# A mixture-of-experts kernel on one core: the last unit's layers 2 and 3 run in two pieces of 256 columns, and each piece takes the final chain by itself

## The chip, the cores and the metric

One core of a Trainium2 chip. The metric is the device time of one execution in microseconds (us); several executions are timed, and their median is given. Engines are called by the profile's names: PE is TensorE (PEld its weight loads), DVE is VectorE, ACT is ScalarE, POOL is GpSimd, SP is SyncE, which here only issues DMAs.

## What is computed

1024 tokens of 128 features go through eight experts of three layers each. A gate picks two experts for each token, and their outputs are summed with the gate's weights. The sum is cut to bf16, divided by a scale, rounded to an 8-bit float, multiplied by a 128x128 matrix, and added to the input with a bias.

```python
gate = xn @ wg_W + wg_b + (genre_embed @ gg_W + gg_b)
topk_w, topk_i = jax.lax.top_k(jax.nn.softmax(gate, axis=-1), 2)
cw = jnp.sum(jax.nn.one_hot(topk_i, E) * topk_w[..., None], axis=-2)
h1 = relu(einsum('bsh,ehm->bsem', x, W1) + b1)
h2 = relu(einsum('bsem,emn->bsen', h1, W2) + b2)
out_e = einsum('bsen,enh->bseh', h2, W3) + b3
cond = einsum('bseh,bse->bsh', out_e, cw).astype(bf16)
x_q = (cond.astype(f32) / s_in).astype(float8_e4m3fn)
y = (x_q @ k_q) * (s_in * s_k)
return x + (y.astype(bf16) + bias)
```

## The kernel before

The work is cut into 16 **units**: one expert on one half (512 tokens, the columns of every tile). `place(u)` gives a unit's expert and half; the last four units, 12 to 15, are experts 6 and 7 on half 0, then experts 6 and 7 on half 1, so that half 0 is done two units early. All matmuls of the experts are float32 numbers split in a high and a low part (`_hi`, `_lo`), so each product is three matmuls (`products`, L822): high weights by high data, low weights by high data, high weights by low data.

For each unit PE runs layer 1 into the PSUM banks `z1` (two banks, one for each 128 of the 256 hidden features), layer 2 into `z2`, and layer 3 into `o_ps[u % 2]`. ACT applies bias and relu. For the last two units (`late_relu2`, L467) it writes both the rounded `h2_hi` (L475) and the whole `h2` (L476) from PSUM, feature block by feature block, and DVE subtracts them into `h2_lo` (`late_h2_low`, L676). Layer 3 of these units (`late_layer3`) waits for one feature block at a time. DVE then multiplies `o_ps` by the gate's weight (`mix`, L685) and adds to `total`.

The order on each engine is the order in which the code is written. An engine whose next instruction waits on a semaphore does nothing behind it.

At the end come the **final chains**. Half 0 goes through in one piece of 512 columns: `cond_out` (L752), on ACT a scaled copy `q_a` (L540), on DVE the quotient `q_v` (L707), its exponent `q_m` (L710) and the rounder `q_r` (L713), on POOL `q_s` (L425) and `cond_q` (L427), on ACT the mark for not-a-number `nan_q` (L534). PE multiplies by `k_q` (L954 and L957, pairs on 128 tokens) into `misc[0]`, ACT writes `y_bf` (L552), POOL adds bias and input (L432, L433), and SP stores.

Half 1 goes through the same steps in two pieces of 256 columns, `PIECES[1]` and `PIECES[2]`, with q_s, cond_q and the last two adds on DVE (L790, L791, L797, L798). Both pieces start together, after layer 3 of unit 15 is done: `by_turns` runs a stage for the first piece, then for the second, then the next stage. On ACT the order after the last relu is: the mark of half 0, the two scaled copies (L546), the two marks, and then the three y_bf in the order of `PIECES`:

```python
for h, c0, c1, n in PIECES[1:]:
    act.wait_ge(piece_chain[n - 1], MIXED)
    act.activation(q_a[:, h, c0:c1], ...)
for piece in PIECES[1:]:
    nan_marks(*piece)
for h, c0, c1, n in PIECES:
    act.wait_ge(y_ps[h], n)
    act.activation(y_bf[:, h, c0:c1], ...)
```

PE takes the matmuls of the final stage in the order of `PIECES` too, behind layer 3 of unit 15.

Of the kernel before, what the change touches and what calls it, by code (L numbers as in the profile page):

```python
# [35 lines left out]
P = 128  # L36
# [10 lines left out]
def adaln_ffn(nc, x, cond, rms_w, wg_W, wg_b, gg_W, gg_b, W1, b1, W2, b2, W3, b3,  # L47
              ffn_kernel, input_scale, kernel_scale, ffn_bias, out):
    B, S, H = x.shape
    E, _, M = W1.shape  # L50
# [30 lines left out]
    with ExitStack() as ctx:  # L81
# [3 lines left out]
        def sem(name):  # L85
            return ctx.enter_context(nc.semaphore(name))
# [8 lines left out]
        w_hi = [sb("w1_hi", [P, 2, 1, M], F32R), sb("w2_hi", [P, 2, MT, M], F32R), sb("w3_hi", [P, 2, MT, H], F32R)]  # L95
# [340 lines left out]
        def _(act):  # L436
            def high_part(l, expert, nth, slot):

                act.wait_ge(w_loaded[l][slot], nth * 16)
                if expert >= 2:  # L440

                    used, per_expert = ((z1_ready, 2 * MT), (z2_ready, 2 * MT), (l3_done, 2))[l]
                    act.wait_ge(used, (expert - 1) * per_expert)
                act.activation(w_hi[l][:, slot, :, :], w_raw[l][:, slot, :, :], ACT.Copy).then_inc(w_hi_ready[l], 1)  # L444
# [22 lines left out]
            def late_relu2(u):  # L467

                expert, _, _, slot = place(u)
                act.wait_ge(l3_done, u - 1)  # L470
                act.wait_ge(h2_lo_ready, min(u - 1, U - 2))
                for m in range(MT):
                    act.wait_ge(z2_ready, u * 2 + (m + 1))
                    bias = bias_cols[:, 1, expert, m:m + 1]
                    act.activation(h2_hi[:, slot, m, :], z2[m][:, :], ACT.Relu, bias=bias).then_inc(late_hi_ready, 1)  # L475
                    act.activation(h2[:, slot, m, :], z2[m][:, :], ACT.Relu, bias=bias).then_inc(h2_ready, 1)  # L476

            high_part(0, 0, 1, 0)
            for h in range(2):
                act.wait_ge(xT_ready, h + 1)  # L480
# [50 lines left out]
            def nan_marks(h, c0, c1, n):  # L531

                act.wait_ge(qv_ready if h == 0 else piece_chain[n - 1], 1 if h == 0 else QUOTIENT)
                act.activation(nan_q[:, h, c0:c1], q_v[:, h, c0:c1], ACT.Copy, scale=BF16_OVERFLOW).then_inc(nan_ready[h], 1)  # L534
# [3 lines left out]
            act.wait_ge(scales_ready, 2)  # L538
            act.wait_ge(cond_ready, 1)
            act.activation(q_a[:, 0, :], cond_out[:, 0, :], ACT.Copy, scale=inv_lo[:, 0:1]).then_inc(qa_ready, 1)  # L540
            late_relu2(U - 1)

            nan_marks(*PIECES[0])
            for h, c0, c1, n in PIECES[1:]:
                act.wait_ge(piece_chain[n - 1], MIXED)
                act.activation(q_a[:, h, c0:c1], cond_out[:, h, c0:c1], ACT.Copy, scale=inv_lo[:, 0:1])\  # L546
                    .then_inc(piece_chain[n - 1], 1)
            for piece in PIECES[1:]:
                nan_marks(*piece)
            for h, c0, c1, n in PIECES:  # L550
                act.wait_ge(y_ps[h], n)
                act.activation(y_bf[:, h, c0:c1], y_bank[h, c0][:, 0:c1 - c0], ACT.Copy, scale=s_both[:, 0:1])\  # L552
                    .then_inc(y_bf_ready[h], 1)

        @block.vector
        def _(dve):
# [114 lines left out]
            def late_h2_low(u, m):  # L671

                slot, n = place(u)[3], (u - (U - 2)) * MT + m + 1
                dve.wait_ge(late_hi_ready, n)
                dve.wait_ge(h2_ready, u * 2 + m + 1)
                dve.tensor_tensor(h2_lo[:, slot, m, :], h2[:, slot, m, :], h2_hi[:, slot, m, :].bitcast(F32),  # L676
                                  ALU.subtract).then_inc(late_lo_ready, 1)
# [28 lines left out]
            def quotient(a, v_lo, v, c):  # L706
                return dve.scalar_tensor_tensor(v, a, inv_hi[:, c:c + 1].bitcast(F32), v_lo, ALU.mult, ALU.add)  # L707

            def exponent(v, m):
                return dve.tensor_scalar(m, v.bitcast(I32), EXPONENT_BITS, None, ALU.bitwise_and)  # L710

            def rounder(m, r):
                return dve.tensor_scalar(r, m.bitcast(F32), F8_LEAST_NORMAL, F8_ROUNDER, ALU.max, ALU.mult)  # L713
# [44 lines left out]
            quotient(cond_out[:, 0, :], q_a[:, 0, :], q_v[:, 0, :], 0).then_inc(qv_ready, 1)  # L758
            dve.wait_ge(qv_ready, 1)
            exponent(q_v[:, 0, :], q_m[:, 0, :]).then_inc(qm_ready, 1)  # L760
            late_h2_low(U - 1, 0)
            dve.wait_ge(qm_ready, 1)
            rounder(q_m[:, 0, :], q_r[:, 0, :]).then_inc(qr_ready, 1)
            late_h2_low(U - 1, 1)
            mix(U - 2)
            dve.wait_ge(summed, U - 3)
            dve.tensor_tensor(total[:, 1, :], total[:, 1, :], weighted[:, 0, :], ALU.add).then_inc(summed, 1)  # L767

            ends = PIECES[1:]
            done = [0] * len(ends)  # L770

            def by_turns(stage):

                for n, (_, c0, c1, _) in enumerate(ends):
                    if done[n]:
                        dve.wait_ge(piece_chain[n], done[n])
                    stage(slice(c0, c1)).then_inc(piece_chain[n], 1)
                    done[n] += 1

            dve.wait_ge(l3_done, U)  # L780
            dve.wait_ge(summed, U - 2)
            last_mix = cw_bc[:, E - 1, N:2 * N]
            by_turns(lambda c: dve.tensor_tensor(q_a[:, 1, c], o_ps[1][:, c], last_mix[:, c], ALU.mult))
            by_turns(lambda c: dve.tensor_tensor(cond_out[:, 1, c], q_a[:, 1, c], total[:, 1, c], ALU.add))
            for n in range(len(ends)):
                done[n] += 1
            by_turns(lambda c: quotient(cond_out[:, 1, c], q_a[:, 1, c], q_v[:, 1, c], 0))
            by_turns(lambda c: exponent(q_v[:, 1, c], q_m[:, 1, c]))
            by_turns(lambda c: rounder(q_m[:, 1, c], q_r[:, 1, c]))
            by_turns(lambda c: dve.tensor_tensor(q_s[:, 1, c], q_v[:, 1, c], q_r[:, 1, c], ALU.add))  # L790
            by_turns(lambda c: dve.tensor_tensor(cond_q[:, 1, c], q_s[:, 1, c], q_r[:, 1, c], ALU.subtract))  # L791

            dve.wait_ge(ffn_bias_loaded, 16)
            for h, c0, c1, n in PIECES[1:]:
# [6 lines left out]
        def _(pe):  # L801
# [13 lines left out]
            def products(bank, parts, start, stop, lo_sem=None, lo_count=0):  # L815

                n, passes = 0, 3 * len(parts)
                for wh, wl, mh, ml in parts:
                    for a, b in ((wh, mh), (wl, mh), (wh, ml)):
                        if lo_sem is not None and n == 2:  # L820
                            pe.wait_ge(lo_sem, lo_count)
                        last = pe.matmul(bank, a, b, start=start and n == 0, stop=stop and n == passes - 1)  # L822
                        n += 1
                return last
# [12 lines left out]
            def layer2(u):  # L837
                expert, w_slot, _, slot = place(u)
                if opens_expert(u):
                    pe.wait_ge(w_lo_ready[1], expert + 1)  # L840
                pe.wait_ge(h1_lo_ready, u + 1)
                for m in range(MT):
                    wait(pe, h2_ready, u * 2 + (m - 1))
                    cols = slice(m * P, (m + 1) * P)
                    products(z2[m][:, :], [(w_hi[1][:, w_slot, k, cols], w_lo[1][:, w_slot, k, cols],
                                            h1_hi[:, slot, k, :], h1_lo[:, slot, k, :]) for k in range(MT)],
                             True, True).then_inc(z2_ready, 1)
# [32 lines left out]
            def late_layer3(u):  # L880

                _, w_slot, _, slot = place(u)
                pe.wait_ge(mixed, u - 1)
                for k in range(MT):
                    pe.wait_ge(late_lo_ready, (u - (U - 2)) * MT + k + 1)
                    last = products(o_ps[slot][:, :], [(w_hi[2][:, w_slot, k, :], w_lo[2][:, w_slot, k, :],
                                                        h2_hi[:, slot, k, :], h2_lo[:, slot, k, :])], k == 0, k == MT - 1)
                last.then_inc(l3_done, 1)
# [93 lines left out]
```

## Time and profile before

| | |
|---|---|
| time, median of 3 runs | 120.19 us (119.78 to 120.3) |
| time of the profiled execution | 119.86 us |
| its span, first to last instruction | 118.0 us |
| PE busy | 103.3 us (88%) |
| DVE busy | 100.4 us (85%) |
| ACT busy | 79.2 us (67%) |
| POOL busy | 50.8 us (43%) |

The span is what the trace covers; 1.86 us lie around it. Times in the trace are counted from the span's start. The shares are means over the whole span: from about 104 us on PE is mostly idle, and the final chains fill the rest, so the end of the trace is read by itself. In the timeline a row has the start, the duration and the engine of an instruction, and in brackets the idle time ahead of it with what ended it. In the chain of waits a row has the start, the length and the work that the end of the kernel hung on.

### The profile page before, as it was taken

To read this page: it belongs to the slowest core of one execution; us is meant where nothing else is said; L and a number is where in the kernel's file an instruction comes from. 1 tells how busy PE (TensorE), PEld (TensorE's weight loads), DVE (VectorE), ACT (ScalarE), POOL (GpSimd) and SP (SyncE) were. 2 spreads that over 40 slices of the span, in tenths; PEclk is the share of its full clock that TensorE was granted. 3 is DMA by queue.
4 is the path that set the end of the run, shared out by engine and by line. 5 is a ranking of instruction groups with operands and counts; after the bars stand their busy time and mean duration, and the time that the engine had idled before them with its cause. 6 is when DMAs were issued, how large, how long until landed. Compare 5 with 4: busy or idle time off the path is not lost.

```text
span 118.0 us, 1467 instructions
## 1 busy us (share of the span) xinstructions
PE 103.3 (88%) x443; PEld 78.9 (67%) x443; DVE 100.4 (85%) x147; ACT 79.2 (67%) x125; POOL 50.8 (43%) x70
## 2 busy tenths in 40 slices
PE   6899999996499999999999999999999999955030
PEld 2575788883368888888888888788878888822020
DVE  1576899999996989899989988997999798899972
ACT  4367869999660778595968786868677587740730
POOL 7756989998704026214440624080411200063180
PEclk9999999999999999999999999999999999999555
DMA  3575210217989900500140032001000000000004
GB/s 124 141 220 136 87 36 6 89 23 183 331 294 415 391 27 0 178 0 6 47 131 0 0 97 81 0 0 44 6 0 0 0 0 0 0 0 3 0 0 178
DMA packets 8487, 9.65 MB, mean 82 GB/s; under 512 B 1640, under 2 KB 7064, under 8 KB 8480
## 3 DMA queue, kind: packets, MB, share of 16 engines
q1 hardware_dynamic: 8352, 9.57, 25.1%
q8 instruction: 3, 0.05, 0.2%
q14 instruction: 4, 0.03, 0.1%
q0 software_dynamic: 128, 0.00, 0.1%
HBM read 9.01 MB, written 0.56 MB: 81 GB/s over the span
## 4 chain that ended last, share of the span: by engine, by line
PE 65%; DVE 22%; issue 4%; DMA 3%; ACT 3%; SPq 1%; DVEq 0%; ACTq 0%
PE z L822 45%; PE o_ps L822 17%; DVE h_lo L609 4%; DMA x_tok<-in_x_dram 3%; DVE h_lo L660 2%; DVE x_tok L798 1%; DVE weighted L685 1%; DVE chosen L646 1%; ACT h_hi L475 1%; DVE by_expert L704 1%; ACT h L476 1%; PE misc L812 1%; DVE total L767 1%; DVE k_nan L722 1%; DVE q_v L707 1%
## 5 line engine op out<-in xcount | busy, mean ns | idle before, releaser
L354 POOL TENSOR_TENSOR w_lo<-w_raw,w_hi 128x256 fp32r<-128x256 f32 (+1 forms) x23 | 28.6, 1255 | 46.4 <-ACT w_hi L444 46.4
L452 ACT ACTIVATE h<-z,bias_cols 128x512 f32<-128x512 f32 x32 | 20.9, 687 | 14.7 <-PE z L822 14.7
L822 PE MATMUL z<-h_hi,w_hi 128*128 128x512 f32 x56 | 22.2, 396 | 2.2 <-DVE h_lo L609 2.2
L660 DVE TENSOR_TENSOR h_lo<-h,h_hi 128x1024 fp32r<-128x1024 f32 x14 | 23.6, 1687 | 0.4
L464 ACT ACTIVATE h<-z,bias_cols 128x512 f32<-128x512 f32 x28 | 18.8, 680 | 7.6 <-PE z L822 6.4
L822 PE MATMUL z<-h_lo,w_hi 128*128 128x512 f32 x56 | 22.1, 395 | 0.0
L822 PE MATMUL z<-h_hi,w_lo 128*128 128x512 f32 x56 | 22.0, 394 | 0.0
L609 DVE TENSOR_TENSOR h_lo<-h,h_hi 128x1024 fp32r<-128x1024 f32 x16 | 20.3, 1269 | 1.1 <-ACT h_hi L456 1.0
L456 ACT ACTIVATE h_hi<-h 128x1024 fp32r<-128x1024 f32 x16 | 17.0, 1060 | 0.5
L822 PE MATMUL o_ps<-h_hi,w_hi 128*128 128x512 f32 x32 | 13.0, 406 | 1.4 <-DVE h_lo L676 1.4
L822 PEld LDWEIGHTS z<-h_hi,w_hi 128*128 128x128 f32 x56 | 10.5, 188 | 4.9 <-DVE h_lo L609 2.6
L822 PE MATMUL z<-x_hi,w_hi 128*128 128x512 f32 x32 | 13.3, 414 | 0.4 <-POOL w_lo L354 0.4
L822 PE MATMUL z<-x_hi,w_lo 128*128 128x512 f32 x32 | 13.0, 407 | 0.0
L822 PE MATMUL z<-x_lo,w_hi 128*128 128x512 f32 x32 | 13.0, 405 | 0.0
L668 DVE CAST h_hi<-h 128x1024 fp32r<-128x1024 f32 x12 | 8.9, 739 | 4.5 <-ACT h L464 3.5
L822 PE MATMUL o_ps<-h_lo,w_hi 128*128 128x512 f32 x32 | 12.7, 396 | 0.0
L822 PE MATMUL o_ps<-h_hi,w_lo 128*128 128x512 f32 x32 | 12.6, 394 | 0.0
L822 PEld LDWEIGHTS z<-h_lo,w_hi 128*128 128x128 f32 x56 | 10.5, 188 | 2.5
L822 PEld LDWEIGHTS z<-h_hi,w_lo 128*128 128x128 f32 x56 | 10.5, 188 | 2.5
L444 ACT ACTIVATE w_hi<-w_raw 128x256 fp32r<-128x256 f32 (+1 forms) x24 | 11.0, 478 | 1.6 <-DMA w_raw<-in_L_cond_W_dram 1.6
L685 DVE TENSOR_TENSOR weighted<-o_ps,cw_bc 128x512 f32<-128x512 f32 x15 | 10.2, 679 | 0.5 <-PE o_ps L822 0.5
L822 PEld LDWEIGHTS o_ps<-h_hi,w_hi 128*128 128x128 f32 x32 | 6.0, 188 | 3.9 <-DVE h_lo L676 1.7
(148 smaller groups left out, 146.6 us busy)
## 6 DMA issues: line engine op xcount, KB each, us to landing
cw_bc<-cw_by_expert SPq DMA_DIRECT2D x8, 512.0 KB, 5.8
w_raw<-in_L_cond_W_dram SPq DMA_DIRECT2D x16, 128.0 KB, 2.2
w_raw<-in_L_cond_W_dram SPq DMA_DIRECT2D x8, 256.0 KB, 2.9
x_tok<-in_x_dram SPq DMA_DIRECT2D x2, 256.0 KB, 3.0
out_dram<-x_tok SPq DMA_DIRECT2D x1, 256.0 KB, 2.0
out_dram<-x_tok SPq DMA_DIRECT2D x2, 128.0 KB, 2.0
bias_rows<-in_L_cond_b_dram SPq DMA_DIRECT2D x2, 8.0 KB, 2.9
k_raw<-in_L_ffn_kernel_dram SPq DMA_DIRECT2D x1, 32.0 KB, 2.9
```

Source lines behind the costliest of these rows:

```text
L354: pool.tensor_tensor(w_lo[l][:, slot, :, :], w_raw[l][:, slot, :, :], w_hi[l][:, slot, :, :].bitcast(F32), ALU.subtract).then_inc(w_lo_rea ...
L444: act.activation(w_hi[l][:, slot, :, :], w_raw[l][:, slot, :, :], ACT.Copy).then_inc(w_hi_ready[l], 1)
L452: act.activation(h1[:, slot, m, :], z1[m][:, :], ACT.Relu, bias=bias_cols[:, 0, expert, m:m + 1])\
L456: act.activation(h1_hi[:, slot, :, :], h1[:, slot, :, :], ACT.Copy).then_inc(h1_hi_ready, 1)
L464: act.activation(h2[:, slot, m, :], z2[m][:, :], ACT.Relu, bias=bias_cols[:, 1, expert, m:m + 1])\
L475: act.activation(h2_hi[:, slot, m, :], z2[m][:, :], ACT.Relu, bias=bias).then_inc(late_hi_ready, 1)
L476: act.activation(h2[:, slot, m, :], z2[m][:, :], ACT.Relu, bias=bias).then_inc(h2_ready, 1)
L609: dve.tensor_tensor(h1_lo[:, slot, :, :], h1[:, slot, :, :], h1_hi[:, slot, :, :].bitcast(F32), ALU.subtract).then_inc(h1_lo_ready, 1)
L660: dve.tensor_tensor(h2_lo[:, slot, :, :], h2[:, slot, :, :], h2_hi[:, slot, :, :].bitcast(F32), ALU.subtract)\
L668: dve.tensor_copy(h2_hi[:, slot, :, :], h2[:, slot, :, :]).then_inc(h2_hi_ready, 1)
L685: dve.tensor_tensor(weighted[:, slot, :], o_ps[slot][:, :], cw_bc[:, expert, half * N:(half + 1) * N], ALU.mult).then_inc(mixed, 1)
L822: last = pe.matmul(bank, a, b, start=start and n == 0, stop=stop and n == passes - 1)
```

## The change

Layer 2 and layer 3 of unit 15 are cut into two pieces of 256 columns, the same as the pieces of the final chain. Piece 0 goes through banks `z2` and `o_ps[1]`, piece 1 through `z1` and `misc[1]`. PE's order becomes: layer 2 of piece 0, layer 3 of unit 14, layer 2 of piece 1, layer 3 of piece 0, layer 3 of piece 1. ACT's relu and DVE's low part run on a piece and a feature block at a time. On DVE the final chain is no longer by turns: most of piece 0's chain stands ahead of piece 1's. On ACT the y_bf of half 0 moves ahead of the scaled copies of half 1. Line numbers in the diff's rows below are those of the changed code.

```diff
+        last_z2 = [z2, z1]
+        last_o = [o_ps[1], misc[1]]
...
+            def last_relu2(piece):
+                expert, _, _, slot = place(U - 1)
+                cols = slice(*PIECES[1 + piece][1:3])
+                act.wait_ge(l3_done, U - 2)
+                act.wait_ge(h2_lo_ready, U - 2)
+                for m in range(MT):
+                    act.wait_ge(last_z2_ready, piece * MT + m + 1)
+                    bias = bias_cols[:, 1, expert, m:m + 1]
+                    act.activation(h2_hi[:, slot, m, cols], last_z2[piece][m][:, cols], ACT.Relu, bias=bias).then_inc(last_hi_ready, 1)
+                    act.activation(h2[:, slot, m, cols], last_z2[piece][m][:, cols], ACT.Relu, bias=bias).then_inc(last_h2_ready, 1)
...
-            late_relu2(U - 1)
-
+            last_relu2(0)
             nan_marks(*PIECES[0])
-            for h, c0, c1, n in PIECES[1:]:
+            last_relu2(1)
...
-            for piece in PIECES[1:]:
-                nan_marks(*piece)
-            for h, c0, c1, n in PIECES:
-                act.wait_ge(y_ps[h], n)
...
+            to_bf16(*PIECES[0])
+            scaled_low(*PIECES[1])
+            nan_marks(*PIECES[1])
+            scaled_low(*PIECES[2])
+            nan_marks(*PIECES[2])
+            to_bf16(*PIECES[1])
+            to_bf16(*PIECES[2])
...
-            late_h2_low(U - 1, 0)
             dve.wait_ge(qm_ready, 1)
             rounder(q_m[:, 0, :], q_r[:, 0, :]).then_inc(qr_ready, 1)
-            late_h2_low(U - 1, 1)
...
+            last_h2_low(0, 0)
+            last_h2_low(0, 1)
             mix(U - 2)
             dve.wait_ge(summed, U - 3)
             dve.tensor_tensor(total[:, 1, :], total[:, 1, :], weighted[:, 0, :], ALU.add).then_inc(summed, 1)
...
+            last_h2_low(1, 0)
+            piece_mix(0)
+            last_h2_low(1, 1)
+            piece_quotient(0)
+            piece_exponent(0)
+            piece_rounder(0)
+            piece_mix(1)
+            piece_round(0)
+            piece_quotient(1)
+            piece_exponent(1)
+            piece_rounder(1)
+            piece_round(1)
...
-            layer2(U - 1)
...
+            last_layer2(0)
             late_layer3(U - 2)
-            late_layer3(U - 1)
+            last_layer2(1)
+            last_layer3(0)
+            last_layer3(1)
```

`piece_mix` is the two instructions L814 (by the gate's weight, from PSUM) and L815 (plus `total`), `piece_round` is q_s and cond_q, `to_bf16` is the y_bf of a piece with its wait for PE, `scaled_low` the scaled copy. The quotient of a piece waits for its scaled copy, as before.

The first place is ACT, from the last relu on. Before, where L546 is the scaled copy of a piece of half 1, L534 the mark, and L552 the y_bf:

```order
L475 ACTIVATE h_hi<-z_1,bias_cols 128x512 [waits z2_ready]
L476 ACTIVATE h<-z_1,bias_cols 128x512
L534 ACTIVATE nan_q<-q_v 128x512 [waits qv_ready]
L546 ACTIVATE q_a<-cond_out,inv_lo 128x256 [waits piece_chain0]
L546 ACTIVATE q_a<-cond_out,inv_lo 128x256 [waits piece_chain1]
L534 ACTIVATE nan_q<-q_v 128x256 [waits piece_chain0]
L534 ACTIVATE nan_q<-q_v 128x256 [waits piece_chain1]
L552 ACTIVATE y_bf<-misc,s_both 128x512 [waits y_ps0]
L552 ACTIVATE y_bf<-z_0,s_both 128x256 [waits y_ps1]
```

And now, where L494 and L495 are the two relus of a piece, L553 the mark, L567 the y_bf and L573 the scaled copy:

```order
L553 ACTIVATE nan_q<-q_v 128x512 [waits qv_ready]
L494 ACTIVATE h_hi<-z_0,bias_cols 128x256 [waits last_z2_ready,h2_lo_ready,l3_done]
L495 ACTIVATE h<-z_0,bias_cols 128x256
L494 ACTIVATE h_hi<-z_1,bias_cols 128x256 [waits last_z2_ready]
L495 ACTIVATE h<-z_1,bias_cols 128x256
L567 ACTIVATE y_bf<-misc,s_both 128x512 [waits y_ps0]
L573 ACTIVATE q_a<-cond_out,inv_lo 128x256 [waits piece_chain0]
L553 ACTIVATE nan_q<-q_v 128x256 [waits piece_chain0]
L573 ACTIVATE q_a<-cond_out,inv_lo 128x256 [waits piece_chain1]
```

The y_bf of half 0, with its wait for PE (y_ps0), has moved from behind both scaled copies to ahead of the first.

The second place is DVE, from half 0's rounder to the last cond_q. Now, where L798 is the low part of h2, L714 `mix`, L835 the add to `total`, L736, L739 and L742 quotient, exponent and rounder:

```order
L742 TENSOR_SCALAR q_r<-q_m 128x512 [waits qm_ready]
L798 TENSOR_TENSOR h_lo<-h,h_hi 128x256 [waits last_h2_ready,last_hi_ready] x2
L714 TENSOR_TENSOR weighted<-o_ps,cw_bc 128x512 [waits summed,cw_bc_loaded6,l3_done]
L835 TENSOR_TENSOR total<-total,weighted 128x512 [waits summed,mixed]
L798 TENSOR_TENSOR h_lo<-h,h_hi 128x256 [waits last_h2_ready,last_hi_ready]
L814 TENSOR_TENSOR q_a<-o_ps,cw_bc 128x256 [waits summed,last_l3_done]
L815 TENSOR_TENSOR cond_out<-q_a,total 128x256 [waits piece_chain0]
L798 TENSOR_TENSOR h_lo<-h,h_hi 128x256 [waits last_h2_ready,last_hi_ready]
L736 SCALAR_TENSOR_TENSOR q_v<-cond_out,inv_hi,q_a 128x256 [waits piece_chain0]
L739 TENSOR_SCALAR q_m<-q_v 128x256 [waits piece_chain0]
L742 TENSOR_SCALAR q_r<-q_m 128x256 [waits piece_chain0]
L814 TENSOR_TENSOR q_a<-misc,cw_bc 128x256 [waits summed,last_l3_done]
```

Before, the low parts of unit 15 were two of 512 columns ahead of `mix`. Now the two of piece 1 stand behind the add to `total`, the last of them just ahead of piece 0's quotient.

The third place is PE, from the last product of layer 3 on piece 1 to the first of the final stage. Now, where L878 is `products`:

```order
L878 MATMUL misc<-h_hi,w_hi 128x256 [waits last_lo_ready,mixed]
L878 MATMUL misc<-h_hi,w_lo 128x256
L878 MATMUL misc<-h_lo,w_hi 128x256
L878 MATMUL misc<-h_hi,w_hi 128x256 [waits last_lo_ready]
L878 MATMUL misc<-h_hi,w_lo 128x256
L878 MATMUL misc<-h_lo,w_hi 128x256
L1035 MATMUL misc<-zeros,nan_q 128x128 [waits nan_ready0,warm_ready,k_q_ready]
L1038 MATMUL misc<-k_q,cond_q 128x128 [waits cond_q_ready]
```

Half 0's final matmuls stood behind all of unit 15's layer 3 before, and still do; the last three of these now wait for the low part that DVE does just ahead of piece 0's quotient.

## Rows read from the trace of the kernel before

**Rows 1.** Chain of waits, end of the kernel: start us, us, what.
```profile
106.66 1.07 DVE total L767
...
108.94 0.52 ACT q_a L546
...
109.48 0.89 DVE q_v L707 x2
...
113.71 1.33 DVE x_tok L798
...
115.27 0.42 DVE x_tok L798
```

**Rows 2.** Timeline of DVE, 102 to 106 us.
```profile
102.75 0.43 DVE L710 TENSOR_SCALAR q_m<-q_v 128x512 int32<-128x512 int32 x1
103.09 0.68 DVE L676 TENSOR_TENSOR h_lo<-h,h_hi 128x512 fp32r<-128x512 f32 x1
103.70 0.42 DVE L713 TENSOR_SCALAR q_r<-q_m 128x512 f32<-128x512 f32 x1
104.23 1.79 DVE L676 TENSOR_TENSOR h_lo<-h,h_hi 128x512 fp32r<-128x512 f32 x1
```

**Rows 3.** Timeline of POOL, at 21.6 us and from 104 us to its end.
```profile
21.56 1.07 POOL L399 TENSOR_TENSOR k_v<-k_v,k_a 128x128 f32<-128x128 f32 x1
...
104.19 1.28 POOL L425 TENSOR_TENSOR q_s<-q_v,q_r 128x512 f32<-128x512 f32 x1 [9.57 <-DVE q_r L713]
105.55 1.62 POOL L427 TENSOR_TENSOR cond_q<-q_s,q_r 128x512 bf16<-128x512 f32 x1
111.54 1.99 POOL L432 TENSOR_TENSOR y_bf<-y_bf,bias_bc 128x512 bf16<-128x512 bf16 x1 [4.37 <-ACT y_bf L552]
113.60 1.15 POOL L433 TENSOR_TENSOR x_tok<-x_tok,y_bf 128x512 f32<-128x512 f32 x1
```

**Rows 4.** Timeline of DVE, beside two of those POOL instructions.
```profile
22.24 1.47 DVE L609 TENSOR_TENSOR h_lo<-h,h_hi 128x1024 fp32r<-128x1024 f32 x1
...
111.76 0.75 DVE L791 TENSOR_TENSOR cond_q<-q_s,q_r 128x256 bf16<-128x256 f32 x2
```

**Rows 5.** Timeline of ACT, 101 to 104 us.
```profile
101.72 0.67 ACT L475 ACTIVATE h_hi<-z,bias_cols 128x512 fp32r<-128x512 f32 x1
...
103.44 0.70 ACT L476 ACTIVATE h<-z,bias_cols 128x512 f32<-128x512 f32 x1
```

**Rows 6.** Timeline of PE and its weight loads, 99 to 113 us.
```profile
99.38 0.40 PE L822 MATMUL z<-h_hi,w_hi 128*128 128x512 f32 x1
...
101.95 0.39 PE L822 MATMUL z<-h_lo,w_hi 128*128 128x512 f32 x1
...
104.00 0.19 PEld L822 LDWEIGHTS o_ps<-h_hi,w_lo 128*128 128x128 f32 x1
...
106.65 0.40 PE L822 MATMUL o_ps<-h_lo,w_hi 128*128 128x512 f32 x1
...
107.29 0.22 PE L954 MATMUL misc<-zeros,nan_q 128*128 128x128 bf16 x1
...
107.57 0.22 PE L957 MATMUL misc<-k_q,cond_q 128*128 128x128 bf16 x1
...
112.43 0.31 PE L957 MATMUL z<-k_q,cond_q 128*128 128x128 bf16 x1
...
112.86 0.31 PE L957 MATMUL z<-k_q,cond_q 128*128 128x128 bf16 x1
```

**Rows 7.** Busy time by stretch: stretch, length, PE, PEld, DVE, ACT, POOL, clock, DMA.
```profile
108.50:109.00 0.50, 0.00 (x0) 0.00 (x0) 0.50 (x3) 0.06 (x1) 0.00 (x0) 0.91 0.00 0
```

**Rows 8.** Groups by line and form, DVE, 92 to 118 us: busy us, mean ns, idle.
```profile
L707 DVE SCALAR_TENSOR_TENSOR q_v<-cond_out,inv_hi,q_a 128x256 f32<-128x256 bf16 x2 | 0.9, 484 | 0.2 <-ACT q_a L546 0.2
L790 DVE TENSOR_TENSOR q_s<-q_v,q_r 128x256 f32<-128x256 f32 x2 | 0.8, 419 | 0.0
...
L710 DVE TENSOR_SCALAR q_m<-q_v 128x256 int32<-128x256 int32 x2 | 0.5, 289 | 0.0
```

More of the change, by code:

```diff
@@ L246, in adaln_ffn @@
         late_lo_ready = sem("late_lo_ready")
+        last_z2_ready = sem("last_z2_ready")
+        last_hi_ready = sem("last_hi_ready")
+        last_h2_ready = sem("last_h2_ready")
+        last_lo_ready = sem("last_lo_ready")
+        last_l3_done = sem("last_l3_done")
         dve_chain = sem("dve_chain")
@@ L540, in _, with to_bf16, scaled_low @@
             act.activation(q_a[:, 0, :], cond_out[:, 0, :], ACT.Copy, scale=inv_lo[:, 0:1]).then_inc(qa_ready, 1)
-            late_relu2(U - 1)
+            last_relu2(0)
             nan_marks(*PIECES[0])
-            for h, c0, c1, n in PIECES[1:]:
+            last_relu2(1)
+            def to_bf16(h, c0, c1, n):
+                act.wait_ge(y_ps[h], n)
+                act.activation(y_bf[:, h, c0:c1], y_bank[h, c0][:, 0:c1 - c0], ACT.Copy, scale=s_both[:, 0:1])\
+                    .then_inc(y_bf_ready[h], 1)
+            def scaled_low(h, c0, c1, n):
                 act.wait_ge(piece_chain[n - 1], MIXED)
@@ L547, in _ @@
                     .then_inc(piece_chain[n - 1], 1)
-            for piece in PIECES[1:]:
-                nan_marks(*piece)
-            for h, c0, c1, n in PIECES:
-                act.wait_ge(y_ps[h], n)
-                act.activation(y_bf[:, h, c0:c1], y_bank[h, c0][:, 0:c1 - c0], ACT.Copy, scale=s_both[:, 0:1])\
-                    .then_inc(y_bf_ready[h], 1)
+            to_bf16(*PIECES[0])
[5 more added lines that the diff above has]
+            to_bf16(*PIECES[2])
         @block.vector
@@ L760, in _, with last_h2_low, on_piece, piece_mix @@
             exponent(q_v[:, 0, :], q_m[:, 0, :]).then_inc(qm_ready, 1)
-            late_h2_low(U - 1, 0)
             dve.wait_ge(qm_ready, 1)
             rounder(q_m[:, 0, :], q_r[:, 0, :]).then_inc(qr_ready, 1)
-            late_h2_low(U - 1, 1)
+            def last_h2_low(piece, m):
+                slot, cols, n = place(U - 1)[3], slice(*PIECES[1 + piece][1:3]), piece * MT + m + 1
+                dve.wait_ge(last_hi_ready, n)
+                dve.wait_ge(last_h2_ready, n)
+                dve.tensor_tensor(h2_lo[:, slot, m, cols], h2[:, slot, m, cols], h2_hi[:, slot, m, cols].bitcast(F32),
+                                  ALU.subtract).then_inc(last_lo_ready, 1)
+            done = [0, 0]
+            def on_piece(piece, stage):
+                if done[piece]:
+                    dve.wait_ge(piece_chain[piece], done[piece])
+                stage(slice(*PIECES[1 + piece][1:3])).then_inc(piece_chain[piece], 1)
+                done[piece] += 1
+            def piece_mix(piece):
+                last_mix = cw_bc[:, E - 1, N:2 * N]
+                dve.wait_ge(last_l3_done, piece + 1)
+                dve.wait_ge(summed, U - 2)
+                on_piece(piece, lambda c: dve.tensor_tensor(q_a[:, 1, c], last_o[piece][:, c], last_mix[:, c], ALU.mult))
+                on_piece(piece, lambda c: dve.tensor_tensor(cond_out[:, 1, c], q_a[:, 1, c], total[:, 1, c], ALU.add))
+                done[piece] += 1
+            def piece_quotient(piece):
+                on_piece(piece, lambda c: quotient(cond_out[:, 1, c], q_a[:, 1, c], q_v[:, 1, c], 0))
+            def piece_exponent(piece):
+                on_piece(piece, lambda c: exponent(q_v[:, 1, c], q_m[:, 1, c]))
+            def piece_rounder(piece):
+                on_piece(piece, lambda c: rounder(q_m[:, 1, c], q_r[:, 1, c]))
+            def piece_round(piece):
+                on_piece(piece, lambda c: dve.tensor_tensor(q_s[:, 1, c], q_v[:, 1, c], q_r[:, 1, c], ALU.add))
+                on_piece(piece, lambda c: dve.tensor_tensor(cond_q[:, 1, c], q_s[:, 1, c], q_r[:, 1, c], ALU.subtract))
+            last_h2_low(0, 0)
+            last_h2_low(0, 1)
             mix(U - 2)
@@ L767, in _ @@
             dve.tensor_tensor(total[:, 1, :], total[:, 1, :], weighted[:, 0, :], ALU.add).then_inc(summed, 1)
[L769 to L791, printed above, removed]
+            last_h2_low(1, 0)
[10 more added lines that the diff above has]
+            piece_round(1)
             dve.wait_ge(ffn_bias_loaded, 16)
@@ L941, in _, with last_layer2, last_layer3 @@
                     layer3(s - 1)
-            layer2(U - 1)
+            def last_layer2(piece):
+                expert, w_slot, _, slot = place(U - 1)
+                cols = slice(*PIECES[1 + piece][1:3])
+                pe.wait_ge(h1_lo_ready, U)
+                for m in range(MT):
+                    if piece == 0:
+                        pe.wait_ge(h2_ready, (U - 1) * MT + m - 1)
+                    of = slice(m * P, (m + 1) * P)
+                    products(last_z2[piece][m][:, cols], [(w_hi[1][:, w_slot, k, of], w_lo[1][:, w_slot, k, of],
+                                               h1_hi[:, slot, k, cols], h1_lo[:, slot, k, cols]) for k in range(MT)],
+                             True, True).then_inc(last_z2_ready, 1)
+            def last_layer3(piece):
+                _, w_slot, _, slot = place(U - 1)
+                cols = slice(*PIECES[1 + piece][1:3])
+                pe.wait_ge(mixed, U - 2)
+                for k in range(MT):
+                    pe.wait_ge(last_lo_ready, piece * MT + k + 1)
+                    last = products(last_o[piece][:, cols], [(w_hi[2][:, w_slot, k, :], w_lo[2][:, w_slot, k, :],
+                                                           h2_hi[:, slot, k, cols], h2_lo[:, slot, k, cols])],
+                                    k == 0, k == MT - 1)
+                last.then_inc(last_l3_done, 1)
+            last_layer2(0)
             late_layer3(U - 2)
-            late_layer3(U - 1)
+            last_layer2(1)
+            last_layer3(0)
+            last_layer3(1)
             pe.wait_ge(k_q_ready, 1)
```

## The prediction

> **What bounds the kernel now.** I read the chain of waits first. Until 102 us it is PE's matmuls; from there it goes ACT, DVE, ACT, DVE, PE, ACT, DVE, and the rows of interest begin with the add to `total`, which ends at 107.73 [rows 1]. Then both pieces of half 1 wait for their scaled copy on ACT (108.94), the first quotient starts at 109.48, and the last add to x ends at 115.69 [rows 1]. So the end is DVE's, and two things count: when piece 0's quotient starts, and how long DVE takes from there.
>
> Then the timelines of DVE and POOL side by side, for durations that are too long. A low part of 512 columns took 0.68 us, the next one 1.79 [rows 2]. POOL's L425 ran from 104.19 to 105.47 [rows 3]; the long low part ended at 106.02, 0.55 after. L427 ended at 107.17 [rows 3] and the add to `total`, 1.07 long [rows 1], 0.56 after. L433 ended at 114.75 [rows 3], and the 256-column add to x that took 1.33 instead of 0.42 [rows 1] ended 0.29 after. The reader is to see one pattern: a DVE instruction with both inputs in SBUF stands still while POOL runs such a one, and needs 0.55 (512 columns) or 0.29 (256) more. It holds the other way too: POOL's small L399 took 1.07, to 22.63, because DVE was in a low part when it came, and L609, which DVE had issued right behind (22.24), took 1.47 and so let POOL pass first [rows 3, 4]. They take turns.
>
> **What changes upstream.** Half 0's rounder now stands ahead of unit 15's low parts. It waits for nothing but the exponent, which ends at 103.18, so at 0.42 it runs to 103.63 [rows 2], and POOL's L425 comes 0.07 later, as from 104.12 to 104.19 [rows 2, 3]. By then DVE is in piece 0's first low part (0.42 as L790 [rows 8], to 103.97). POOL's turn: 1.15, what L433 took with nothing ahead of it [rows 3], to 105.12. The second low part ends 0.29 later, 105.41. `mix` of unit 14 reads PSUM and isn't held: to 106.02. POOL's L427 takes 105.41 to 106.56, so the add to `total` ends at 107.11, 0.62 earlier than now. Behind it: low part (0.34 without a dependence, half of two in 0.75 less overlap [rows 4]), the product (0.35), the dependent add (0.03 + 0.42), the second low part (0.34): DVE is through at 108.58.
>
> ACT's relus cost nothing here. Four of 512 columns start 0.57 apart, 101.72 to 103.44 [rows 5]; the first four are now half as wide and end before 103.4, and piece 1's four, behind the mark of half 0, end near 105.3, ahead of DVE's 107.0. PE's 36 matmuls of 256 columns for 18 of 512: at 512 columns the twelve from 99.38 to 101.95 start 0.234 apart [rows 6]. No 256-column row exists: half is 0.117, a whole weight load 0.19 [rows 6]. I take 0.126, since at 512 a start costs 0.02 over the streaming, and it matters little: 0.19 would end piece 1's layer 2 near 105.4, its relus near 106, still before DVE's 107.0. Only the last three matmuls below are on the path, 0.2 us.
>
> **The wait that the change adds.** Piece 0's quotient needs its scaled copy, and on ACT that copy is now queued behind half 0's y_bf, which waits for PE. PE does half 0's final matmuls behind layer 3 of piece 1, which waits for DVE's last low part, at 108.58. So DVE waits for a loop through PE and ACT that starts with its own last instruction. Its length: the third matmul of such a group starts 0.63 after the low part (106.02 to 106.65 [rows 2, 6]); at 256 columns 0.42, so 109.00. The first of eight bf16 matmuls follows at 109.13. They start 0.056 apart at full clock (107.29 to 107.57, five steps) or 0.107 at half (112.43 to 112.86, four), and end 0.22 or 0.31 after the start [rows 6]: 109.74 or 110.19. Then y_bf, 0.57 to the next start on ACT [rows 5], and the copy, 0.52 [rows 1], with some hundredths between: the quotient starts at **110.9 or 111.3**, not 109.48. The granted clock fell to half just before 109.0 now [rows 7], 1.2 us after PE's last matmul; in the change PE has done less since 104 by then, so I take the half: **+1.9 us**. This stall is 2.4 to 2.8 us of idle DVE, where there was 0.2 [rows 8]. Behind the same wait ACT holds both copies and both marks, so piece 1 can't go ahead either.
>
> **The chain behind it.** Now, by turns, the second piece fills the gap between dependent steps: from the first quotient to the last cond_q 3.03 us (109.48 to 112.51 [rows 1, 4]). In the change a step waits for the one ahead (0.03 and the whole duration), and product and add of piece 1 come in between: 0.48 and 0.29 twice each for quotient and exponent, the rounder like the exponent, 0.42 for each of the six with two inputs [rows 8], 4.67 in all with the gaps, less the overlaps where a step depends on nothing. Behind the last cond_q it was 3.18 (to 115.69), of which POOL's hold 0.91 and piece 0's two adds that stood ahead; now piece 0's adds are out of the way while PE and ACT do piece 1, and it is 1.9: PE 0.58, ACT 0.5, two dependent adds 0.8. Together 6.57 for 6.21: **+0.36**.
>
> POOL's L433 moves: L432 follows y_bf, about 0.3 ahead of the quotient, and takes 1.99 [rows 3], so L433 falls into DVE's round of piece 0. It holds q_s until 1.15 are over: **+1.1**. Before, its hold is already in the 3.18, so this isn't counted twice; bounds are 0 and 1.15.
>
> The rest costs nothing. PE's banks `z1` and `misc[1]` have been read long before; ACT's four and DVE's one more instruction are in the sums above; SP's last store starts with the last add, as now, 2.3 us before the end of the span.
>
> **Sum:** 119.86 for the profiled execution + 1.9 + 0.36 + 1.1 = **123.2 us**. The median of the three runs is 0.33 above that execution; the range takes this in. At full clock and with L433 in a gap it would be 121.6.
>
> L432 itself: while it was recorded, 111.54 to 113.53, DVE's two cond_q took 0.75 as ever [rows 3, 4], so I let it hold nothing. The Trainium skill, SBUF — State Buffer, Who interferes with whom, says that a VectorE instruction with two SBUF inputs contends with a GpSimd instruction that reads SBUF, and that the later of the two is blocked outright. By that rule L432 holds DVE as well; the trace agrees at L425, L427 and L433, and not at L432.
>
> **Rivals.** (1) L432 holds too. It would start 0.3 ahead of piece 0's quotient, which then waits 1.7, and L433 takes the next turn from the exponent: 2.65 of holds instead of 1.1, so 124.7. For it: the three other POOL instructions. Against it: the unheld cond_q. This is what the rule of the Trainium skill above would make of it. (2) Not slower: the holds upstream vanish. If L425 and L427 fall where DVE reads PSUM, the low part loses no 1.1 and the add to `total` no 0.5; DVE is through at 107.1, the quotient starts at 109.5 as now, and without L433's hold only the 0.36 is left: 120.2, no change. It decides from 107.2 on; for over 0.5% faster DVE would have to be through by 106.2. Against it: POOL comes 0.07 after the rounder, in the middle of two low parts. (3) The loop exists but runs at full clock and L433 falls in a gap: 121.6.
>
> **Chances.** Forecast, with neighbours from 122.3 to 124: 0.57; (1) 0.14; (3), or some of the holds gone, 121 to 122.3: 0.17; (2) 0.08; faster, if the loop doesn't form or PE gets to half 0 sooner: 0.04. The range, 121.2 to 124.7, leaves out (2), faster, and the ends of (1) and (3). About 0.5% is what a measurement of this kernel can tell from no change: faster 0.04, same 0.08, slower 0.88.
>
> **What would show it.** In the changed profile: DVE idle for over 2 us ahead of piece 0's quotient, put down to ACT's scaled copy; ahead of that copy ACT's y_bf of half 0, waiting for PE; the add to `total` ending near 107.1 with long DVE rows beside L425 and L427; a long row beside L433; from the first quotient to the last cond_q near 5.8. The prediction is wrong if the quotient starts before 110, if no idle time of DVE stands there, or if PE's layer 3 of piece 1 is done long before DVE's second low part ends.

## The result, and the profile after

| | before | changed |
|---|---|---|
| first series, median | 120.13 us (119.78 to 120.3, 4 runs) | 124.21 us (122.51 to 124.98, 4 runs) |
| second series, median | 119.81 us (118.7 to 120.15, 7 runs) | 124.17 us (123.3 to 124.81, 4 runs) |

The ratio is 1.031 (95% interval 1.021 to 1.041) in the first series and 1.037 (1.029 to 1.046) in the second. The change makes the kernel slower by 3 to 4%. Executions over 1.5% above the fastest of their kernel are left out of the ratios but not of the medians, and the first trace is of one of these.

Each series left a trace of the changed kernel. DVE's instructions ahead of the change are the same in all kernels here, yet in twelve traces the product of unit 13's `mix` starts anywhere from 98.65 to 100.39 us. So I count from there to the end of the last add to x, and call that **the stretch**. It is 16.11 us in the kernel before (99.58 to 115.69). The forecast column is the prediction's sum, 16.11 + 1.9 + 0.36 + 1.1 us, laid out over the parts.

| part of the stretch | before | forecast | second trace | first trace |
|---|---|---|---|---|
| to the end of the add to `total` | 8.15 | 7.53 | 7.50 | 7.49 |
| from there to piece 0's quotient | 1.75 | 4.27 | 3.81 | 4.56 |
| quotient to the last cond_q's end | 3.03 | 5.77 | 6.18 | 6.18 |
| from there to the last add's end | 3.18 | 1.90 | 1.86 | 1.86 |
| sum | 16.11 | 19.47 | 19.35 | 20.09 |

First the timeline of DVE in the second trace of the changed kernel, the rows that answer to [rows 1, 2]:

```profile
103.95 1.84 DVE L798 TENSOR_TENSOR h_lo<-h,h_hi 128x256 fp32r<-128x256 f32 x2
...
106.43 1.05 DVE L835 TENSOR_TENSOR total<-total,weighted 128x512 f32<-128x512 f32 x1
...
108.52 0.42 DVE L798 TENSOR_TENSOR h_lo<-h,h_hi 128x256 fp32r<-128x256 f32 x1
111.29 1.15 DVE L736 SCALAR_TENSOR_TENSOR q_v<-cond_out,inv_hi,q_a 128x256 f32<-128x256 bf16 x1 [2.35 <-ACT q_a L573]
112.47 1.13 DVE L739 TENSOR_SCALAR q_m<-q_v 128x256 int32<-128x256 int32 x1
...
117.05 0.42 DVE L829 TENSOR_TENSOR cond_q<-q_s,q_r 128x256 bf16<-128x256 f32 x1
...
118.91 0.42 DVE L854 TENSOR_TENSOR x_tok<-x_tok,y_bf 128x256 f32<-128x256 f32 x1
```

The bracket on the quotient is the reading that matters: 2.35 us in which DVE does nothing, ended by ACT's scaled copy. Behind it are two rows that are too long, 1.15 where the quotient needs 0.48 and 1.13 where the exponent needs 0.29 [rows 8]. Then ACT in the same trace:

```profile
105.13 0.51 ACT L495 ACTIVATE h<-z,bias_cols 128x256 f32<-128x256 f32 x1
110.17 0.69 ACT L567 ACTIVATE y_bf<-misc,s_both 128x512 bf16<-128x512 f32 x1 [4.53 <-PE misc L1038]
110.76 0.49 ACT L573 ACTIVATE q_a<-cond_out,inv_lo 128x256 f32<-128x256 bf16 x1
```

ACT is idle for 4.53 us, ended by PE, with the scaled copy queued behind y_bf all that time; its input had been there since 108.61. PE in the same trace, and its clock:

```profile
109.00 0.39 PE L878 MATMUL misc<-h_hi,w_hi 128*128 128x256 f32 x1 [0.45 <-DVE h_lo L798]
109.22 0.28 PE L878 MATMUL misc<-h_hi,w_lo 128*128 128x256 f32 x1
109.34 0.28 PE L878 MATMUL misc<-h_lo,w_hi 128*128 128x256 f32 x1
109.46 0.23 PE L1035 MATMUL misc<-zeros,nan_q 128*128 128x128 bf16 x1
...
109.86 0.27 PE L1038 MATMUL misc<-k_q,cond_q 128*128 128x128 bf16 x1
```

```profile
109.00:110.00 1.00, 1.00 (x11) 0.86 (x11) 0.00 (x0) 0.00 (x0) 0.00 (x0) 0.95 0.03 8
110.00:111.00 1.00, 0.13 (x2) 0.00 (x0) 0.00 (x0) 0.83 (x2) 0.00 (x0) 0.50 0.00 0
```

So the loop is there, and it can be read off: DVE's low part (to 108.94), PE (109.00 to 110.13), ACT's y_bf and copy (to 111.25), DVE's quotient. Here the clock (the column before the last two) stayed full until 109.90, when PE's part of the loop was nearly done. In the first trace it fell near 108.9, ahead of the loop, and the bracket is longer:

```profile
112.17 1.15 DVE L736 SCALAR_TENSOR_TENSOR q_v<-cond_out,inv_hi,q_a 128x256 f32<-128x256 bf16 x1 [3.10 <-ACT q_a L573]
```

Last, POOL in the second trace, against [rows 3]:

```profile
104.12 1.39 POOL L432 TENSOR_TENSOR q_s<-q_v,q_r 128x512 f32<-128x512 f32 x1 [9.10 <-DVE q_r L742]
105.59 1.34 POOL L434 TENSOR_TENSOR cond_q<-q_s,q_r 128x512 bf16<-128x512 f32 x1
111.00 1.15 POOL L439 TENSOR_TENSOR y_bf<-y_bf,bias_bc 128x512 bf16<-128x512 bf16 x1 [4.07 <-ACT y_bf L567]
112.23 1.21 POOL L440 TENSOR_TENSOR x_tok<-x_tok,y_bf 128x512 f32<-128x512 f32 x1
```

L439, the add of the bias, takes 1.15 where the same add was recorded at 1.99 (L432 of the code before). It ends at 112.15, and the quotient 0.29 later; L440 ends at 113.44, and the exponent 0.16 later.

### The profile page after: what moved, and what is told of

The parts are those of the page before. It is cut to its first block, busy times and chain, and to the rows that moved or that the text cites. A ratio compares the mean times of both kernels' runs of the same rounds, so it can differ in the third digit from the quotient of the medians.

```text
span 122.4 us, 1514 instructions
## 1 busy us (share of the span) xinstructions
PE 105.2 (86%) x461; PEld 80.8 (66%) x461; DVE 101.9 (83%) x149; ACT 79.9 (65%) x129; POOL 48.8 (40%) x70
## 4 chain that ended last, share of the span: by engine, by line
PE 65%; DVE 23%; issue 4%; DMA 3%; ACT 3%; SPq 1%; DVEq 0%; ACTq 0%
PE z L878 43%; PE o_ps L878 16%; DVE h_lo L638 4%; DMA x_tok<-in_x_dram 3%; DVE h_lo L689 2%; DVE h_lo L798 2%; DVE q_v L736 1%; DVE q_m L739 1%; DVE k_a L757 1%; DVE chosen L675 1%; DVE weighted L714 1%; DVE by_expert L733 1%; ACT y_bf L567 1%; PE misc L868 1%; DVE k_nan L751 1%
## 5 line engine op out<-in xcount | busy, mean ns | idle before, releaser
L361 POOL TENSOR_TENSOR w_lo<-w_raw,w_hi 128x256 fp32r<-128x256 f32 (+1 forms) x23 | 27.5, 1208 | 48.5 <-ACT w_hi L451 48.5
L878 PE MATMUL z<-h_hi,w_hi 128*128 128x512 f32 (+1 forms) x60 | 22.9, 381 | 2.7 <-DVE h_lo L638 2.7
L878 PE MATMUL z<-h_lo,w_hi 128*128 128x512 f32 (+1 forms) x60 | 22.8, 380 | 0.0
L878 PE MATMUL z<-h_hi,w_lo 128*128 128x512 f32 (+1 forms) x60 | 22.7, 379 | 0.0
L878 PEld LDWEIGHTS z<-h_hi,w_hi 128*128 128x128 f32 x60 | 11.3, 188 | 5.4 <-DVE h_lo L638 3.2
L878 PE MATMUL z<-x_hi,w_hi 128*128 128x512 f32 x32 | 13.3, 415 | 0.4 <-POOL w_lo L361 0.4
L878 PE MATMUL o_ps<-h_hi,w_hi 128*128 128x512 f32 (+1 forms) x32 | 12.9, 402 | 0.8 <-DVE h_lo L798 0.7
L878 PE MATMUL z<-x_hi,w_lo 128*128 128x512 f32 x32 | 13.0, 407 | 0.0
L878 PE MATMUL z<-x_lo,w_hi 128*128 128x512 f32 x32 | 13.0, 406 | 0.0
L878 PEld LDWEIGHTS z<-h_hi,w_lo 128*128 128x128 f32 x60 | 11.3, 188 | 2.3
L878 PEld LDWEIGHTS z<-h_lo,w_hi 128*128 128x128 f32 x60 | 11.3, 188 | 2.3
L878 PE MATMUL o_ps<-h_hi,w_lo 128*128 128x512 f32 (+1 forms) x32 | 12.4, 388 | 0.0
L878 PE MATMUL o_ps<-h_lo,w_hi 128*128 128x512 f32 (+1 forms) x32 | 12.4, 387 | 0.0
L714 DVE TENSOR_TENSOR weighted<-o_ps,cw_bc 128x512 f32<-128x512 f32 x15 | 10.2, 680 | 0.5 <-PE o_ps L878 0.5
L878 PEld LDWEIGHTS o_ps<-h_hi,w_hi 128*128 128x128 f32 x32 | 6.0, 188 | 3.1 <-DVE h_lo L798 0.9
```

Source lines behind the costliest of these rows:

```text
L361: pool.tensor_tensor(w_lo[l][:, slot, :, :], w_raw[l][:, slot, :, :], w_hi[l][:, slot, :, :].bitcast(F32), ALU.subtract).then_inc(w_lo_rea ...
L714: dve.tensor_tensor(weighted[:, slot, :], o_ps[slot][:, :], cw_bc[:, expert, half * N:(half + 1) * N], ALU.mult).then_inc(mixed, 1)
```

## The experiments

The theory after the result: the loss is DVE's wait for the loop and POOL's two holds, and as a third thing the chain of single dependent steps, most of which the shorter tail pays back. The rivals: the clock or PE makes the stall; the holds are hidden; the split itself costs.

**The changed kernel again.**

> The changed kernel, unchanged, for a second trace. If the stall is made by the order of the instructions, DVE again stands idle for about 3 us ahead of piece 0's quotient, ended by ACT's scaled copy, and the time lies 2 to 4% above the kernel before. If the stall of the first trace was an accident of that execution, it is under 1 us here.

Measured: ratio 1.037, idle time 2.35; this is the second trace above. The stall is no accident, but its size isn't fixed.

**The copy first.** Half 0's y_bf goes behind piece 0's copy and mark.

```diff
-            to_bf16(*PIECES[0])
             scaled_low(*PIECES[1])
             nan_marks(*PIECES[1])
+            to_bf16(*PIECES[0])
             scaled_low(*PIECES[2])
```

> The changed kernel with one move on ACT: half 0's y_bf goes behind the scaled copy and the mark of piece 0. Theory (the loop through PE and ACT is the stall): the idle time ahead of piece 0's quotient falls from 3.1 us to 0.3 to 0.5, and the time falls by 2 to 2.8 us against the changed kernel; it doesn't reach the kernel before, as POOL's two adds still hold DVE by about 1.5 us. Rival (the clock or POOL is the cause): the time changes by under 0.7 us.

Measured: 121.59 us (120.37 to 121.79), 2.58 below the changed kernel of the same series, ratio to the kernel before 1.014 (1.006 to 1.022); the stretch 17.48. DVE's timeline:

```profile
108.12 0.48 DVE L736 SCALAR_TENSOR_TENSOR q_v<-cond_out,inv_hi,q_a 128x256 f32<-128x256 bf16 x1 [0.24 <-ACT q_a L573]
...
110.88 1.26 DVE L736 SCALAR_TENSOR_TENSOR q_v<-cond_out,inv_hi,q_a 128x256 f32<-128x256 bf16 x1
112.18 1.13 DVE L739 TENSOR_SCALAR q_m<-q_v 128x256 int32<-128x256 int32 x1
```

The idle time is 0.24, and piece 0's quotient is 0.48 long: one line's place makes the stall. The holds have moved to piece 1's quotient and exponent, as POOL's two adds come when half 0's y_bf is done, whichever steps DVE is in by then. PE's clock was at half from 108 us on here, so the clock doesn't make the stall.

**Half 0's matmuls early.** The same loop cut on PE instead, with ACT's order as in the change. `final` is the body of the old loop over `PIECES`, made a function.

```diff
             last_layer3(0)
-            last_layer3(1)
             pe.wait_ge(k_q_ready, 1)
             pe.wait_ge(warm_ready, 2)
-            for h, c0, c1, n in PIECES:
...
+            final(*PIECES[0])
+            last_layer3(1)
+            final(*PIECES[1])
+            final(*PIECES[2])
```

> The changed kernel with one move on PE: half 0's final matmuls go ahead of layer 3 of piece 1; ACT keeps its order. Theory (the stall is a loop: DVE waits for ACT's copy, that for half 0's y_bf, that for PE behind piece 1's layer 3): half 0's y_bf is done before piece 0's copy is asked for, so ACT's order no longer matters, and the idle time ahead of the quotient, 2.3 to 3.1 us in the changed kernel, is under 0.5. POOL's two adds come near 108 and hold DVE there instead, 1.5 to 2.3 us together. From the start of unit 13's mix to the end of the last add 17.4 to 18.0 us, where the changed kernel has 19.3 to 20.1 and the kernel before 16.1. Rival (ACT's order alone makes the stall): it stays above 2 us.

Measured: 121.01 us, ratio 1.011 (1.005 to 1.016); the stretch 17.27, a little below what I gave. DVE:

```profile
108.42 1.37 DVE L798 TENSOR_TENSOR h_lo<-h,h_hi 128x256 fp32r<-128x256 f32 x1
109.72 1.37 DVE L736 SCALAR_TENSOR_TENSOR q_v<-cond_out,inv_hi,q_a 128x256 f32<-128x256 bf16 x1
```

No idle time stands ahead of the quotient, and the holds (0.95 and 0.89) have moved once more. The stall falls away by either cut, so it takes both orders together, ACT's and PE's.

**Without POOL's adds.** Half 0 of the output stays the input here.

```diff
-            link(pool.tensor_tensor(y_part, y_part, bias, ALU.add))
-            pool.tensor_tensor(x_part, x_part, y_part, ALU.add).then_inc(y_out_ready[0], 1)
+            pool.memset(y_bf[:, 0, 0:1], 0.0).then_inc(y_out_ready[0], 1)
```

> The changed kernel without POOL's two adds on half 0: bias and y are not added to x there, and half 0 of the output is the input. Theory (each of the two holds DVE once, 0.67 at the quotient and 0.83 at the exponent): quotient 0.48 and exponent 0.29 long, the idle time ahead of the quotient still 3.1, the time 1.3 to 1.6 us below the changed kernel. Rival (the holds are hidden behind other waits): under 0.4 us.

Measured: 122.03 us, 2.1 below the changed kernel of the same series, more than I gave. By the stretch it is 18.49, which is 1.60 below the first trace. Quotient and exponent:

```profile
110.59 0.49 DVE L735 SCALAR_TENSOR_TENSOR q_v<-cond_out,inv_hi,q_a 128x256 f32<-128x256 bf16 x1 [2.99 <-ACT q_a L572]
111.11 0.29 DVE L738 TENSOR_SCALAR q_m<-q_v 128x256 int32<-128x256 int32 x1
```

The stall is as in the first trace, and so was the clock, at half from 108 us on. From the first quotient to the last cond_q it takes 4.69 us (110.59 to 115.28), for 6.18 with the adds: the holds are 1.49.

**PE kept busy.**

```diff
+WARM = 6
...
             last_layer3(0)
+            for _ in range(WARM):
+                pe.matmul(z2[0][:, :], warm[:, 0:P], warm[:, :], start=True, stop=True)
             last_layer3(1)
```

> The changed kernel with six matmuls of zeros, 512 columns of bf16, between layer 3 of piece 0 and of piece 1, into a bank that is no longer used. Theory (of the 3.1 us loop, 0.6 to 0.7 is the half clock): the granted clock stays full through half 0's final matmuls, the idle time ahead of the quotient is 2.4 to 2.5, the time 0.6 to 0.9 us below the changed kernel. Rival (the clock is the cause of the stall as a whole): the idle time under 1 us.

Measured: 123.20 us, 1.0 below the changed kernel of the series, with intervals that overlap: the ratio to the kernel before is 1.031 (1.023 to 1.039), where it was 1.037 (1.029 to 1.046). The clear sign is in the trace, idle time and clock (which is 1.00 from 106 us on as well):

```profile
109.95 1.15 DVE L737 SCALAR_TENSOR_TENSOR q_v<-cond_out,inv_hi,q_a 128x256 f32<-128x256 bf16 x1 [2.30 <-ACT q_a L574]
```

```profile
110.00:111.00 1.00, 0.00 (x0) 0.00 (x0) 1.00 (x1) 0.00 (x0) 0.92 (x2) 1.00 0.00 0
```

At full clock the stall is 2.30, at half 2.99 and 3.10. The clock explains 0.6 to 0.8 of it and why two executions differ; 2.3 stay.

**Both causes gone, and the kernel before without its hold.** Half 0's adds are left out in both kernels.

> The changed kernel with the copy of piece 0 ahead of half 0's y_bf, and without POOL's two adds on half 0 (bias and y are not added to x there). Theory (loop and holds are all that the change loses): 1.6 us less than with the copy first alone, 15.7 to 16.1 us from unit 13's mix to the end, so no slower than the kernel before. Rival (the chain of single dependent steps costs more than reckoned): above 16.3.

> The kernel before, without POOL's two adds on half 0 (bias and y are not added to x there). By the sum, one hold of 0.9 us goes, at the add to x of piece 0: 15.1 to 15.4 us from unit 13's mix to the end for 16.1. If so, the split still loses 0.4 to 0.8 us against it once loop and holds are gone on both sides.

Measured stretches: 15.96 (100.08 to 116.04) for the split with the copy first, 15.18 (99.86 to 115.04) for the kernel before. Both lie in what I gave. So with loop and holds away the split is still 0.78 us longer than the kernel before without its own hold; 0.2 of this is piece 1's quotient waiting for its copy, which still stands behind half 0's y_bf (it starts 0.55 after the cond_q ahead of it, 111.58 to 112.13, for 0.34 in the second trace). The times are 120.03 us (4 runs) and 119.30 us (10 runs); the latter's ratio to the kernel before is 0.999 (0.995 to 1.004), so the 0.93 by which its stretch got shorter doesn't show in the time.

**By turns.** The split kept up to the low parts, the final chain by turns, ACT as in the kernel before, half 0's adds on DVE; and beside it the chain one piece after the other, with the copy first and the same adds. `piece_sum` and `piece_rest` are the q_s and the cond_q of a piece.

```diff
             last_h2_low(1, 0)
+            last_h2_low(1, 1)
             piece_mix(0)
-            last_h2_low(1, 1)
-            piece_quotient(0)
...
             piece_mix(1)
...
+            for stage in (piece_quotient, piece_exponent, piece_rounder, piece_sum, piece_rest):
+                for piece in range(2):
+                    stage(piece)
```

> The changed kernel with PE's, ACT's and DVE's pieces up to the low parts kept, the final chain by turns again and ACT's order as in the kernel before, and half 0's two adds on DVE. Theory (what the split still loses once loop and holds are gone, 0.8 us, is the chain of single dependent steps): 15.1 to 15.6 us from unit 13's mix to the end, where the kernel before with the adds on DVE has 15.3. Rival (the loss is in the split itself, 24 more matmul starts and four more low parts): 16 or more.

> The changed kernel with piece 0's copy ahead of half 0's y_bf and half 0's two adds on DVE, the final chain one piece after the other as in the change. Theory (the chain of single dependent steps): 16.2 to 16.7 us from unit 13's mix to the end, 0.8 to 1.4 above the same kernel by turns. Rival (the order of the chain is worth nothing): within 0.3 of it.

Measured stretches: 15.43 (100.33 to 115.76) and 16.28 (100.39 to 116.67), as expected. From the first quotient to the last cond_q it is 3.29 us by turns:

```profile
110.08 0.48 DVE L731 SCALAR_TENSOR_TENSOR q_v<-cond_out,inv_hi,q_a 128x256 f32<-128x256 bf16 x1
...
112.62 0.75 DVE L826 TENSOR_TENSOR cond_q<-q_s,q_r 128x256 bf16<-128x256 f32 x2
```

and 4.71 one after the other, where the quotient starts 0.55 earlier, counted from unit 13's `mix`:

```profile
109.59 0.49 DVE L731 SCALAR_TENSOR_TENSOR q_v<-cond_out,inv_hi,q_a 128x256 f32<-128x256 bf16 x1 [0.24 <-ACT q_a L568]
...
113.87 0.43 DVE L824 TENSOR_TENSOR cond_q<-q_s,q_r 128x256 bf16<-128x256 f32 x1
```

The order of the chain, with the order of ACT and of the low parts that goes with it, costs 0.85 in these traces. The times are 119.88 and 120.20 us, ratios to the kernel before 1.003 (0.998 to 1.007) and 1.005 (1.000 to 1.011); they point the same way, but can't tell the two apart. The split alone, by turns, is no gain either: with the same adds on DVE the unsplit kernel has 15.31.

**The kernel before, half 0's adds on DVE.** Of the versions that do all the work this one has the lowest median.

```diff
-            link(pool.tensor_tensor(y_part, y_part, bias, ALU.add))
-            pool.tensor_tensor(x_part, x_part, y_part, ALU.add).then_inc(y_out_ready[0], 1)
...
-            for h, c0, c1, n in PIECES[1:]:
+            for h, c0, c1, n in PIECES:
                 y_part, x_part, bias = out_parts(h, c0, c1)
```

> The kernel before, with half 0's two adds on DVE, behind the last cond_q and ahead of the adds of half 1, instead of on POOL. DVE has 0.84 us there in which it waits for PE and ACT. The hold of 0.9 goes, and two adds of 512 columns come, about 0.45 and 0.7, most of them in that wait: 15.4 to 15.9 us from unit 13's mix to the end, 0.2 to 0.7 below the kernel before. Rival (the adds push half 1's back by their whole length): 16.1 or more.

Measured: 119.28 us (12 runs) for 120.06 (29 runs), ratio 0.994 (0.989 to 1.000); the stretch 15.31 (98.75 to 114.06), 0.8 below the kernel before and a little better than I gave. In the time the gain is 0.6%, barely clear of none. DVE's timeline:

```profile
110.93 0.75 DVE L786 TENSOR_TENSOR cond_q<-q_s,q_r 128x256 bf16<-128x256 f32 x2
111.60 0.41 DVE L792 TENSOR_TENSOR y_bf<-y_bf,bias_bc 128x512 bf16<-128x512 bf16 x1
112.05 0.69 DVE L793 TENSOR_TENSOR x_tok<-x_tok,y_bf 128x512 f32<-128x512 f32 x1
112.66 0.28 DVE L792 TENSOR_TENSOR y_bf<-y_bf,bias_bc 128x256 bf16<-128x256 bf16 x1
```

The two adds fill the time in which DVE waited for PE and ACT (0.84 us), and the hold on the add to x [rows 1] is gone.

## Why the prediction came out as it did

The time, 124.21, lies in the range (121.2 to 124.7) and 1.0 above the number. That the sum meets the second trace's stretch within 0.12 us is luck: its wait was 0.46 too long there, and its chain with POOL's holds 0.41 too short. By its steps:

**Upstream: right.** The add to `total` was to end 0.62 earlier, counted from unit 13's `mix`; it ended 0.65 earlier. The hold on the second low part is in the pair of 1.84, where two unheld ones take 0.75, and the one on the add is in its 1.05. The 256-column float32 matmuls start 0.12 apart (109.22 to 109.34, and twelve of them alike in layer 2), below the 0.126 that I took and close to half of 0.234. One reading was off, without weight in the sum: the chain of waits leaves PE at 99.56 us, not at 102.

**The wait that the change adds: right in kind, its size depends on the execution.** I gave 2.4 us of idle time at full clock and 2.8 at half, and took the latter for the sum. By the prediction's own times, 110.9 and 111.3 less 108.58, it should have read 2.3 and 2.7, and 1.8 in the sum for 1.9. Measured were 2.35 and 2.30 with the clock full through the loop, and 2.99 and 3.10 with it at half. So the half clock, which the sum counts on, came ahead of the loop in one execution of the changed kernel and not in the other. It also costs more than I reckoned, since the three float32 matmuls slow down too: from the first of them to the final stage's first matmul it is 0.46 in the second trace (109.00 to 109.46) and 0.81 in the first (109.13 to 109.94). Cutting the loop on ACT or on PE removed the stall, so its cause is shown, and not only read off the trace.

**The chain: right.** 4.67 us without holds, 4.69 measured; 1.9 for the tail, 1.86 measured. The expensive part is the order, 0.85 us of the stretch, by comparison of one after the other with by turns.

**POOL's adds: mis-sized, and the first rival had the mechanism.** I let the add of the bias hold nothing, because two cond_q beside it took 0.75 as ever, and priced the other add at 1.1. In the changed kernel both hold DVE, 0.67 at the quotient and 0.84 at the exponent, 1.5 together. L440 (the prediction's L433) holds the exponent, not q_s, although the exponent has one input and the prediction's pattern was of instructions with two. Rival (1) said so, but took 1.99 for the bias add's duration and came to 2.65. Of the 1.99 of [rows 3], some 0.84 was waiting, as I read it: the same instruction takes 1.15 when it finds DVE idle. So the recorded length of a POOL instruction beside a busy DVE was no measure here of what it would cost. That the add of the bias holds DVE as well is by the rule of the Trainium skill given in the prediction (SBUF — State Buffer, Who interferes with whom), and here the trace agrees with it at L432, L434 and L439 of the changed code, which hold a low part, the add to `total` and the quotient (1.15 us for 0.48), each with two inputs in SBUF. That the exponent is held by L440 too is read from the trace (1.13 us for 0.29).

**What stays open.** Sum and traces agree within 0.7 us on the stretch (19.47 for 19.35 and 20.09). The medians differ by 4.1 and 4.4 us, and the rest lies outside the stretch: in where it starts, and in the 1.8 to 2.6 us around the span. I did not look for the cause of that scatter, nor for what decides at which instant the clock falls. Nor is it settled why POOL, in the kernel before, let three DVE instructions in a row pass ahead of it, where elsewhere it took the next turn.

## What to carry to other kernels

When a chain is cut in pieces, look at the wait that stands ahead of each piece on every in-order engine: a conversion of finished work, put first because its data seem long ready, held the copy that the critical engine needed, and its own release hung on that engine's last instruction. Two chains of small dependent steps are worth running by turns; one after the other, the stretch was 0.85 us longer here. And work given to an idle engine isn't free if its instructions hold those of the critical one, as POOL's adds did: in the traces half 0's adds cost less on the critical engine itself, in its own wait.

## What the runs showed of the hardware

- A DVE instruction with one input (the exponent, 256 columns) is held by a POOL instruction as one with two inputs is: 1.13 us instead of 0.29, ending 0.16 after POOL.
- A POOL add of 128x512 that waits for DVE seems to show the wait in its own duration: 1.99 us in the kernel before, 1.15 in the changed one, where DVE was idle when it came.
- Float32 matmuls of 256 columns, each with a weight load of 128x128, start 0.12 us apart at full clock, although the weight load is recorded at 0.19.
- The granted clock fell to half between 107.8 and 110.2 us in seven traces with PE's instructions in the same order (8.5 to 9.9 us after the start of unit 13's `mix`); with six more matmuls of zeros it stayed full to 111.3 (12.6 us).
